# Block sums by wide matmuls and a fold, a new order of loads, and weight preparation in another order

## The edit

Block sums: the block indicator becomes the weights (32 columns, one set for each tile, built in wemb once the condition product has read it), and the data are streamed 256 columns wide into one of four row groups of a bank. The four groups are then copied out and added up by two small matmuls against `fold`. Loads: wemb first, then the columns and x; wqkv after the first quarter, the gain rows after the second. ScalarE evacuates the first quarter ahead of the second quarter's statistics. VectorE: wout is prepared first, the diagonals later, the sums of |w| in halves, and the first ternary step after a move. Some warming matmuls change in number.

```diff
@@ sync
+            sp.dma_start(wemb[:, :, :], w_emb.rearrange("(k p) n -> p k n", p=P)).then_inc(ld_emb, 16)
             sp.dma_start(col[:, :], cols).then_inc(ld_col, 16)
             for b in range(B):
                 sp.dma_start(xs[:, TPB * b:TPB * b + TPB, :],
                              x[S * b:S * b + S, :].rearrange("(t p) d -> p t d", p=P)).then_inc(ld_x[b], 16)
                 if b == 0:
-                    sp.dma_start(wemb[:, :, :], w_emb.rearrange("(k p) n -> p k n", p=P)).then_inc(ld_emb, 16)
+                    sp.dma_start(wqkv[:, :, :], w_qkv.rearrange("(k p) n -> p k n", p=P)).then_inc(ld_qkv, 16)
+                if b == 1:
                     sp.dma_start(row[:, 0:2 * DH], rows[:, 0:2 * DH].broadcast_to([P, 2 * DH])).then_inc(ld_gain, 16)
-                    sp.dma_start(wqkv[:, :, :], w_qkv.rearrange("(k p) n -> p k n", p=P)).then_inc(ld_qkv, 16)
@@ gpsimd
-            step(pool.memset(block_of[:, :], 0.0))
-            for j in range(P // BLK_TOKENS):
-                step(pool.memset(block_of[BLK_TOKENS * j:BLK_TOKENS * (j + 1), j:j + 1], 1.0))
...
+            pool.wait_ge(cond_ready, 1)
+            step(pool.memset(block_cols, 0.0))
+            for j in range(P // BLK_TOKENS):
+                at = wemb[BLK_TOKENS * j:BLK_TOKENS * (j + 1), 0, 0:T * B * BLK]
+                step(pool.memset(at[:, j::B * BLK + P // BLK_TOKENS], 1.0))
...
-            pool.wait_ge(w_summed, 2)
+            pool.wait_ge(w_summed, 2 * KD)
@@ scalar
             rms_x(0)
-            rms_x(1)
             act.wait_ge(mod_ready, 1)
             evac_xT(0)
-            for b in range(2, B):
+            for b in range(1, B):
                 rms_x(b)
@@ vector
             for b in range(B):
+                if b == 1:
+                    key_gain()
...
-                    dve.wait_ge(ld_gain, 16)
-                    dve.tensor_tensor(gg[:, :], r("g_q"), r("g_k"), ALU.mult).then_inc(gg_ready, 1)
...
+                    step(dve.tensor_reduce(fold, ident[:, :].rearrange("p (g n) -> p n g", n=B * BLK), AX.X, ALU.add))
...
+            out_weights()
             scales(w1s, ld_w1, s1, s1i, w1_inv)
             move_qT(T - 1)
-            out_weights()
             scales(w2s, ld_w2, s2, s2i, w2_inv)
             move_o(0)
-            scale_diagonals()
-            weight_sum(0, wsyn, ld_syn)
+            weight_sum(0, 0, wsyn, ld_syn)
+            weight_sum(0, 1, wsyn, ld_syn)
             move_o(1)
             for b in range(B):
...
                 if b == 1:
-                    weight_sum(1, wfin, ld_fin)
+                    weight_sum(1, 0, wfin, ld_fin)
                 if b == 2:
-                    ternary_low(wsyn, 0)
+                    scale_diagonals()
                 move_oTn(b)
                 if b + 1 < B:
                     move_o(2 * b + 2)
+                if b == 2:
+                    ternary_low(wsyn, 0)
...
                 if b == 1:
-                    ternary_scales()
+                    weight_sum(1, 1, wfin, ld_fin)
                 if b + 1 < B:
                     move_o(2 * b + 3)
+                if b == 1:
+                    ternary_scales()
...
+            dve.wait_ge(br4_ready, 1)
+            dve.tensor_copy(br4, bank(1)[:, 0:D]).then_inc(br4_moved, 1)
             dve.wait_ge(br_ready, 1)
@@ tensor
-            keep_warm(12, 6)
+            keep_warm(7, 6)
...
+            keep_warm(2, 6)
             pe.wait_ge(consts, 1)
             transpose_x(0)
-            keep_warm(7, 6)
+            keep_warm(5, 6)
...
             def block_sums(src, t, first=False, last=False):
-                for k in range(KD):
-                    at = B * BLK * k + P // BLK_TOKENS * t
-                    ins = nc.tensor.matmul(bank(1)[:, at:at + P // BLK_TOKENS], src[:, t, P * k:P * k + P], block_of[:, :],
-                                           start=(first and t == 0 and k == 0), stop=last, skip_group_check=True)
-                return ins
+                j = t % 4
+                return nc.tensor.matmul(bank(1)[32 * j:32 * j + 32, 0:D], block_cols[:, t, :], src[:, t, :],
+                                        start=(first and t < 4), stop=(last and t >= 4), tile_position=(0, 32 * j))
...
+            ins.then_inc(br4_ready, 1)
+            keep_warm(2, 6)
+            pe.wait_ge(br4_moved, 1)
+            for k in range(KD):
+                ins = nc.tensor.matmul(bank(0)[:, B * BLK * k:B * BLK * k + B * BLK], br4[:, P * k:P * k + P], fold,
+                                       start=True, stop=True)
             ins.then_inc(br_ready, 1)
...
+            keep_warm(1, 6)
             pe.wait_ge(keys_sq, 1)
...
-            keep_warm(7, 6)
+            keep_warm(8, 6)
             pe.wait_ge(att_ready, 1)
```

More of the change, by code:

```diff
@@ L104, in build @@
         round_col = sb("round_col", [P, 1])
-        block_of = sb("block_of", [P, P // BLK_TOKENS])
         rank8 = sb("rank8", [P, 8])
@@ L161, in build @@
         x2f = wemb[:, :, :].rearrange("p k (b n) -> p b k n", b=2)
+        block_cols = wemb[:, 0, 0:T * B * BLK].rearrange("p (t n) -> p t n", t=T)
+        fold = wemb[:, 0, T * B * BLK:T * B * BLK + B * BLK]
         x2h = w1q[:, :, :].rearrange("p f d -> p (f d)").rearrange("p (k n) -> p k n", k=KD)
@@ L203, in build @@
         gmax = sb("gmax", [P, FT])
-        wsum = sb("wsum", [P, 2])
-        wtot = sb("wtot", [P, 2])
+        wsum = sb("wsum", [P, 2 * KD])
+        wtot = sb("wtot", [P, 2 * KD])
         wsc = sb("wsc", [P, 2])
@@ L218, in build @@
         raw = bank(3)[:, 0:B * BLK]
-        kss = bank(0)[:, 0:B * BLK]
+        kss = bank(1)[:, 0:B * BLK]
+        br4 = yT[:, 1, 2 * D:3 * D]
         keys_2 = yT[:, 1, 0:KD * B * BLK]
@@ L336, in build @@
         x1_ready = sem("x1_ready")
+        br4_ready = sem("br4_ready")
+        br4_moved = sem("br4_moved")
         br_ready = sem("br_ready")
@@ L816, in _, with key_gain @@
             dve.tensor_copy(ident_h[:, :], ident[:, :]).then_inc(casts, 1)
+            def key_gain():
+                dve.wait_ge(ld_gain, 16)
+                dve.tensor_tensor(gg[:, :], r("g_q"), r("g_k"), ALU.mult).then_inc(gg_ready, 1)
+                dve.wait_ge(gg_ready, 1)
+                step(dve.tensor_reduce(ggmax[:, :], gg[:, :], AX.X, ALU.max, apply_absolute_value=True))
+                dve.tensor_scalar(nbound[:, :], ggmax[:, :], -(float(DH) ** 0.5), None, ALU.mult).then_inc(gg_ready, 1)
             for b in range(B):
+                if b == 1:
+                    key_gain()
                 dve.wait_ge(x_rms, b + 1)
@@ L833, in _ @@
                     ins.then_inc(mod_ready, 1)
-                    dve.wait_ge(ld_gain, 16)
-                    dve.tensor_tensor(gg[:, :], r("g_q"), r("g_k"), ALU.mult).then_inc(gg_ready, 1)
-                    dve.wait_ge(gg_ready, 1)
-                    step(dve.tensor_reduce(ggmax[:, :], gg[:, :], AX.X, ALU.max, apply_absolute_value=True))
-                    dve.tensor_scalar(nbound[:, :], ggmax[:, :], -(float(DH) ** 0.5), None, ALU.mult).then_inc(gg_ready, 1)
+                    step(dve.tensor_reduce(fold, ident[:, :].rearrange("p (g n) -> p n g", n=B * BLK), AX.X, ALU.add))
             def move_qT(t):
@@ L888, in quantise, with weight_sum @@
                 dve.tensor_scalar(q[:, :, :], w[:, :, :], ROUND, -ROUND, ALU.add, ALU.add).then_inc(w_quant, 1)
-            def weight_sum(i, w, ld):
+            def weight_sum(i, half, w, ld):
                 dve.wait_ge(ld, 16)
-                dve.tensor_reduce(wsum[:, i:i + 1], w[:, :, :], AX.XY, ALU.add,
+                n = w.shape[1] // 2
+                dve.tensor_reduce(wsum[:, 2 * i + half:2 * i + half + 1], w[:, n * half:n * half + n, :], AX.XY, ALU.add,
                                   apply_absolute_value=True).then_inc(w_summed, 1)
@@ L896, in ternary_scales @@
                 dve.wait_ge(w_total, 1)
-                step(dve.tensor_scalar(wsc[:, :], wtot[:, :], 1.0 / (HID * D), None, ALU.mult))
+                step(dve.tensor_reduce(wsc[:, :], wtot[:, :].rearrange("p (i h) -> p i h", h=2), AX.X, ALU.add))
+                step(dve.tensor_scalar(wsc[:, :], wsc[:, :], 1.0 / (HID * D), None, ALU.mult))
                 step(dve.tensor_scalar(th[:, :], wsc[:, :], 1e-8, 0.5, ALU.add, ALU.mult))
@@ L1048, in _ @@
                                   ALU.mult).then_inc(f2_scaled, 1)
+            dve.wait_ge(br4_ready, 1)
+            dve.tensor_copy(br4, bank(1)[:, 0:D]).then_inc(br4_moved, 1)
             dve.wait_ge(br_ready, 1)
-            dve.tensor_copy(brT[:, :, :].rearrange("p k n -> p (k n)"), bank(1)[:, 0:KD * B * BLK]).then_inc(br_moved, 1)
+            dve.tensor_copy(brT[:, :, :].rearrange("p k n -> p (k n)"), bank(0)[:, 0:KD * B * BLK]).then_inc(br_moved, 1)
             dve.wait_ge(keys_rms, 1)
```

## The computation

```python
# layer 0: adaptive RMS norm, attention with normalised q and k, then an int8 feed-forward
xn  = rms_norm(x, g_norm) * (1 + scale) + shift          # scale, shift = emb @ W_emb + b_emb
q, k, v = heads(xn @ W_qkv);  q, k = rms_norm(q, g_q), rms_norm(k, g_k)
o   = softmax(q @ k.T / 4) @ v
y   = o + o @ W_out
h   = gelu(int8_linear(y, w1) + b1)                      # scales from max|y| and max|w1| per row
x1  = x + int8_linear(h, w2) + b2
# layer 1: attention over sums of blocks of 32 tokens, then a sparse ternary feed-forward
block_repr = x1.reshape(B, 8, 32, D).sum(2)
keys = rms_norm(block_repr @ Wk.T) * rms_weight
att  = softmax(keys @ query) @ block_repr
x2   = layernorm(x1 + att @ Wo.T)
z    = x2 @ ternary(W_syn).T + b_syn                     # ternary scale = mean|W|
out  = x1 + layernorm(x2 + top_10_percent(z) @ ternary(W_out).T + b_out)
```

## Where the time went without the edit

| what | before |
|---|---|
| timed runs, median | 262.14 us |
| profiled execution: its time, its span | 259.77 us, 258.0 us |
| PE busy | 208.3 us (81%) |
| VectorE (DVE) busy | 180.1 us (70%) |
| ScalarE (ACT) busy | 149.7 us (58%) |
| GpSimd (POOL) busy | 152.1 us (59%) |
| PE busy from 13.8 to 45.0 us | 29.42 of 31.20 us |
| PE busy from 45.0 to 64.1 us, granted clock | 10.89 of 19.10 us, 0.89 |
| PE busy from 64.1 to 106.0 us, granted clock | 39.39 of 41.90 us, 0.93 |
| PE busy from 121.2 to 139.9 us, granted clock | 16.77 of 18.70 us, 0.73 |

### Profiler output for the unedited kernel

The page is one execution under the profiler, slowest core; times in us unless marked ns, Lnnn a source line. Parts: engine busy times, 40 slices in busy tenths (PEclk is TensorE's granted clock), DMA queues, the critical chain, the costliest instruction groups (busy, mean ns, idle before and its releaser), DMA issues.

```text
span 258.0 us, 3933 instructions
## 1 busy us (share of the span) xinstructions
PE 208.3 (81%) x1377; PEld 125.6 (49%) x1377; DVE 180.1 (70%) x322; ACT 149.7 (58%) x232; POOL 152.1 (59%) x268
## 2 busy tenths in 40 slices
PE   6589997960999998868979998698889795579850
PEld 2456664520555554523649663343346572467440
DVE  2168888799468565889696278775658769549863
ACT  4287878990468761559350304748968795693210
POOL 6006977354000099910345514799897898878885
PEclk9999999996599999999659799889799999589997
DMA  5999300000000000000000000000000000000101
GB/s 132 376 370 387 125 3 1 3 3 0 0 3 0 3 3 0 0 0 3 0 1 0 3 0 0 1 3 0 0 1 1 0 3 0 20 20 3 43 32 50
DMA packets 6677, 10.25 MB, mean 40 GB/s; under 512 B 641, under 2 KB 5505, under 8 KB 6529
## 3 DMA queue, kind: packets, MB, share of 16 engines
q1 hardware_dynamic: 6656, 9.99, 11.2%
HBM read 8.94 MB, written 1.05 MB: 39 GB/s over the span
## 4 chain that ended last, share of the span: by engine, by line
PE 34%; POOL 29%; DVE 17%; issue 8%; ACT 7%; DMA 3%; SPq 1%; POOLq 0%; ACTq 0%; DVEq 0%
POOL ne L552 8%; PE banks L1268 5%; PE banks L1316 5%; DMA xs<-in_x 3%; PE banks L1348 3%; PE banks L1454 3%; PE banks L1438 3%; POOL rs L429 3%; POOL nt L554 3%; POOL xb L522 3%; PE banks L1300 3%; PE banks L1272 2%; POOL late L584 2%; POOL late L573 2%; ACT stacks L732 2%
## 5 line engine op out<-in xcount | busy, mean ns | idle before, releaser
L777 ACT ACTIVATE early<-vaug,nt 128x1024 bf16<-128x1024 f32 x40 | 45.8, 1145 | 16.1 <-POOL nt L554 8.9
L675 ACT ACTIVATE probs<-banks,nbound 128x1024 f32<-128x1024 f32 x32 | 34.3, 1121 | 16.8 <-PE banks L1300 16.6
L1237 PE MATMUL banks<-ident_h 128*128 128x512 f16 x151 | 40.8, 419 | 2.2 <-DVE ident_h L816 2.2
L1580 PE MATMUL banks<-wfin,probs 128*128 128x256 f32 x96 | 24.3, 410 | 4.1 <-ACT probs L785 4.1
L1237 PEld LDWEIGHTS banks<-ident_h 128*128 128x128 f16 x151 | 15.6, 108 | 20.4 <-issue 6.5
L1580 PEld LDWEIGHTS banks<-wfin,probs 128*128 128x128 f32 x96 | 19.4, 207 | 7.5 <-issue 3.8
L552 POOL TENSOR_SCALAR ne<-signs,na,nb 128x1 f32<-128x1 f32 x32 | 21.5, 672 | 1.6 <-ACT early L777 1.5
L1268 PE MATMUL banks<-wqkv,xnT 128*128 128x512 f32 x32 | 15.4, 603 | 3.6 <-ACT xnT L640 3.6
L1316 PE MATMUL banks<-probs,vaug 128*32 128x256 f32 x256 | 18.0, 401 | 0.2 <-ACT probs L675 0.2
L1126 DVE SCALAR_TENSOR_TENSOR w1s<-vaug,tpos 128x1024 f32<-128x1024 f32 x8 | 10.2, 1274 | 7.9 <-POOL tpos L559 7.9
L1300 PE MATMUL banks<-stacks 64*128 64x256 f16 x128 | 13.1, 282 | 2.6 <-ACT probs L675 1.4
(11 more groups left out here) (212 smaller groups left out, 520.6 us busy)
## 6 DMA issues: line engine op xcount, KB each, us to landing
row<-in_rows SPq DMA_DIRECT2D x1, 1536.0 KB, 11.6
xs<-in_x SPq DMA_DIRECT2D x4, 256.0 KB, 8.5
w1s<-in_w SPq DMA_DIRECT2D x1, 1024.0 KB, 13.5
w2s<-in_w SPq DMA_DIRECT2D x1, 1024.0 KB, 9.9
wsyn<-in_wsyn_t SPq DMA_DIRECT2D x1, 1024.0 KB, 11.5
wfin<-in_wout_t SPq DMA_DIRECT2D x1, 1024.0 KB, 13.8
out_x<-late SPq DMA_DIRECT2D x8, 128.0 KB, 1.7
wqkv<-in_w_qkv SPq DMA_DIRECT2D x1, 768.0 KB, 8.1
```

Of the source, the lines that this page charges most:

```text
L675: nc.scalar.activation(probs[:, u % 4, :], pairs[u % 2][:, :], ACT.Exp, bias=nbound[:, 0:1], scale=DH ** -0.5 / QK_SCALE ** 2).then_inc(ex ...
L777: nc.scalar.activation(junk[len(counts) % 2], zp[:, t % 4, :], ACT.Sign, bias=nt[:, t, i:i + 1], accum_out=signs[:, t, i:i + 1]).then_inc( ...
L1237: nc.tensor.matmul(bank(bk), ident_h[:, :], ident_h[:, :].unsqueeze(1).broadcast_to([P, 4, P]), start=True, stop=True)
L1580: ins = nc.tensor.matmul(bank(6 + t % 2)[:, 0:D], hT[:, t % 2, P * f:P * f + P], tfin[:, f, :], start=(f == 0), stop=(f == FT - 1))
```

## Timing with the edit

Run time went down by 3.3%.

The changed kernel takes 253.33 us (median; 249.91 to 253.87) against 261.65 us of the kernel before in the same comparison: a ratio of 0.967, 95% interval 0.961 to 0.974, so 8.3 us less. Ratios and their intervals here leave out executions in a slower state, medians and ranges do not. The profiled executions differ less, 253.53 against 259.77 us, since that of the changed kernel lies near the top of its own range and that of the kernel before near the bottom of its own.

| starts at | before | after | earlier by |
|---|---|---|---|
| first projection | 13.83 | 12.72 | 1.1 |
| second projection | 16.93 | 16.79 | 0.1 |
| first transposition of attention output | 64.12 | 58.13 | 6.0 |
| row of scales, behind the last attention step | 105.78 | 97.15 | 8.6 |
| VectorE's scaling of y | 108.52 | 99.89 | 8.6 |

What follows compares the result with a forecast made beforehand. The prediction took three separate waits as the bound: 3.3 (start) + 5.5 (weight preparation) + 1.4 (block sums) = 10.2 us off 262.14, or 252; with one us given back, 253 us, range 248.5 to 257.5.

Steps and rivals of the forecast that it cites:

- that chain: VectorE's weight preparation: wout additions early and diagonals late take nearly 7 us off, counted as 5.5 us.
- the one microsecond that it gave back: Taken off the summed gain: one us for TensorE's clock and for diagonals that may meet other GpSimd work.
- the way to end slower: Attention loop: GpSimd holds diagonals and halved sums, second feed-forward at half clock; some 13 us back, 265 us; slower 0.03.
- the start: Evacuation ahead of second-quarter statistics: first projection at 10 to 10.8 us, head start of about 3.3 us kept.
- the first pass of the block sums: Behind the last GELU's maximum: about 1.5 us of its 3.84 us counts, the new form saves 1.4 us.
- nothing for the second: Second pass of the block sums: shorter, but copy, two folding and two more warming products follow, so zero.

## Looking back

### Why the prediction came out right, and which steps of it were off

The main cause of the 8.3 us is that VectorE no longer waits for GpSimd. Two pairs of small VectorE operations, the additions to wout and the diagonals, took 3.56 and 3.45 us beside GpSimd's 3.60 us scalings of w1s and w2s; started while GpSimd was idle they take 0.48 and 0.47. TensorE, which waited 6.79 us for VectorE behind them, now waits 1.16. With only these two pairs moved in the kernel before, it took 255.56 us against 262.63 (ratio 0.978, 0.967 to 0.989); with only these two put back into the changed kernel it took 260.43 us in place of 253.33, and both waits were back at 3.56 and 3.45 us. The Trainium skill, SBUF — State Buffer, section "Who interferes with whom", calls the port pair that VectorE and GpSimd share an exclusive lock. The traces agree: the held pairs end 0.3 us after GpSimd's operation does (at 54.72 and 61.28 us, GpSimd's at 54.37 and 61.00). The page also says that an operation with at most one input from SBUF, outside the two-port modes, does not contend; the reductions of w2s, 2.28 us beside GpSimd against 2.27 alone, agree.

- The prediction took 5.5 us for that chain. In the profiles the first transposition of attention output starts 6.0 us earlier, 0.4 of them from ahead of the chain, and 8.6 us are saved by the end of attention. The mechanism and the size were right; the further 2.6 us were not foreseen. They are TensorE's clock behind the wait: before, the granted clock fell to 0.50 while TensorE stood idle and was still there from 64 to 70 us, and from the first transposition to the first product with wout it took 7.57 us; now the clock stays at 1.00 and the same stretch takes 4.93. From there to the end of attention nothing differs.
- It named a further clash of VectorE with GpSimd only within the one microsecond that it gave back, for the diagonals, and as the way to end slower, by the moved operations in the attention loop. The diagonals met nothing. A clash came, but elsewhere, and this step failed: VectorE's quantisation of y now meets GpSimd's bias preparation, and from the scaling of y to the first feed-forward product it takes 6.01 us in place of 3.31. The cause is the halved sum of |wfin|, whose second half was put late: GpSimd's total over all partitions waits for it, and the bias preparation for the total. With that half taken early the changed kernel took 248.05 us (247.40 to 248.55), 5.3 us less, with 2.78 us in that stretch; some 2 us of the 5.3 are TensorE's clock in the two feed-forward products behind it.
- It took 3.3 us for the start, by a first projection at 10 to 10.8 us. That term was too large: in the profiled execution the first projection began at 12.72 us, 1.1 us earlier than before, and the second only 0.1 us earlier. The durations before did not hold: the condition products took 3.41 us in place of 1.95 and the first projection 2.94 in place of 1.96. The start alone gave a ratio of 0.998 (0.988 to 1.008). Executions differ much here. In the four traces with the old start the second projection begins at 16.4 to 18.2 us, in the five with the new one at 12.7 to 16.8, and only in one of these, with condition products of 2.28 us, did the first projection come as early as forecast (9.59 us). So 1 to 2 us is a fairer estimate.
- It took 1.4 us for the first pass of the block sums and nothing for the second. Measured: the maximum of the hidden layer waits 0.31 us for TensorE in place of 1.34, 1.0 us less, and from the first scaled tile to the key products it is 4.88 us in place of 5.64. Together that is 1.8 us. The old sums in the changed kernel cost 1.7 us by medians and 2.7 by the traces.
- It gave one microsecond back for TensorE's clock. In the profiled execution the second feed-forward product indeed lost 1.15 us (8.69 against 7.54 for its 56 last products); but with the block sums alone in the kernel before these products took 7.68 us, so thinner sums do not as such cost the clock.

So 253.33 us agrees with the 253 us forecast partly because errors cancel: the weight preparation brought more than was counted and the start less, and a second clash, uncounted, took back some 5 us with the clock behind it.

### What to carry to other kernels

A small VectorE operation that lasts as long as a GpSimd operation beside it is waiting, not working: move it to where GpSimd is idle, and read its true cost there. Where TensorE stood idle for it, look at the clock behind the idle stretch too: here that was 2.6 us on top of the wait. Then look at what else on GpSimd will be met when the chain comes earlier, and start that work earlier too; what feeds it, here half of a sum, must not be put late only because it looks off the path. The time of a part tried alone can hold more than the part: of 4.1 us with the block sums alone, 1.6 stood ahead of them in the trace. Read the part's own stretch, and leave it out of the whole as well as trying it alone.

### What the runs showed of the hardware that was not expected

- GpSimd's total over the partitions is listed with 0.45 us, and in four traces VectorE read its result within a microsecond of its end, but the next GpSimd operation starts 6.8 to 7.4 us after its end in every trace, with no wait that the profile shows (6.78 us in the run with the half taken early). Whatever follows such a total on GpSimd was late by that much here.
- An operation on 128x8 numbers, 0.22 us alone, took 1.01 us beside GpSimd: the size of this operation said nothing of what the clash cost.
- In the changed kernel TensorE's products took nearly twice as long until about 14.9 us, though it was busy without a gap from 2.69 us on (12.21 of 12.21 us) and the granted clock reads 1.00 there. In front stood seven wide warming products and then condition products of four columns; before, there were twelve wide ones. In the four traces with twelve the condition products took 1.84 to 2.20 us, in four of the five with seven 3.41, and in the fifth 2.28. Whether the number of wide products or the moment of the condition products matters wasn't tried.
- The granted clock fell to its lower level both behind an idle stretch (0.65 from 58 to 64 us before, TensorE not busy at all) and in busy ones (0.59 from 124 to 128 us before, busy 3.63 of 4 us, behind 32 products of four columns). The Trainium skill, TensorE: Matmul & The Clock Gate, section "HAM oscillation — how this bites in real kernels", describes the first; no run here settles the second, since with the new sums the clock fell as well (0.50 from 122 to 126 us after).
